# Transposes of probabilities and input by 32x32 squares on VectorE and a trip over DRAM, and bulk transfers issued by ScalarE

## What was changed

VectorE's transpose turns each 32x32 square of a tile in place; the squares then have to change places among the four bands of 32 partitions. SyncE writes them to a scratch in DRAM, one transfer for each band in pieces of 32 values (128 bytes), and reads them back in rows of 128 values. This replaces TensorE's transposes of the probabilities in all rows (steps TP, PW, PR, PH, PL) and of the input in all rows but the first (TV, TW, TR, TH, TL). The buffer of probabilities becomes double. The lo part of every second hidden unit moves from VectorE to GpSimd. The loads of x and of the residual, and the stores, are issued by ScalarE; SyncE issues the gates' and the squares' transfers, in the common order. The order of work is written anew throughout (not shown), and four small buffers of the choice of experts now share space.

```diff
-        prob = sb("prob", [P, S])
+        prob = sb("prob", [P, 2, S])
...
+        square_dram = nc.dram_tensor("square_scratch", (4, S // SQUARE, SQUARE, BANDS, SQUARE), F32,
+                                     kind="Internal").ap()
...
+            def squares_out(of, tiles, slot, into):
+
+                for a in range(BANDS):
+                    band = slice(a * SQUARE, (a + 1) * SQUARE)
+                    to = square_dram[slot, 0:tiles * BANDS, :, a].rearrange("g i k -> i g k")
+                    sp.dma_start(to, of[band].rearrange("i (g k) -> i g k", k=SQUARE)).then_inc(into, 16)
+
+            def squares_back(to, tiles, slot, into):
+
+                of = square_dram[slot, 0:tiles * BANDS].rearrange("(g b) i a k -> (b i) g (a k)", b=BANDS)
+                sp.dma_start(to.rearrange("p (g s) -> p g s", s=P), of).then_inc(into, 16)
+
+            def input_out(r, h):
+                sp.wait_ge(x_squares, 2 * (r - 1) + h + 1)
+                squares_out(xp_half(h), NT, 2 + h, x_left[h])
+
+            def input_back(r, h):
+                sp.wait_ge(x_left[h], 16 * BANDS * r)
+                squares_back(xp_half(h), NT, 2 + h, x_back[h])
+
+            def prob_out(r, i):
+                sp.wait_ge(p_squares, NT * r + i + 1)
+                squares_out(prob[:, i % 2, 0:(i + 1) * P], i + 1, i % 2, p_left[i % 2])
+
+            def prob_back(r, i):
+                sp.wait_ge(p_left[i % 2], 16 * BANDS * (HALF * r + i // 2 + 1))
+                squares_back(prob[:, i % 2, 0:(i + 1) * P], i + 1, i % 2, p_back[i % 2])
...
-            for r in range(NB):
-                for u in range(4):
-                    next_gates(r, u)
-                if r:
-                    store(r - 1, 3)
-                    for k in (2, 0, 1, 3):
-                        next_residual(r - 1, k)
-                for u in range(4, 12):
-                    next_gates(r, u)
-                if r + 1 < NB:
-                    write_gates(r + 1)
-                for u in range(12, 16):
-                    next_gates(r, u)
-                if r + 2 < NB:
-                    sp.wait_ge(sum_lo, 4 * (r + 2))
-                    load_ahead(r + 2, slice(0, NT), xp_in)
-                for k in (2, 0, 1):
-                    store(r, k)
-            store(NB - 1, 3)
+            for step in WORK:
+                kind = step[0]
+                if kind == "GW":
+                    write_gates(step[1])
+                elif kind == "GS":
+                    next_gates(*step[1:])
+                elif kind == "TW":
+                    input_out(*step[1:])
+                elif kind == "TR":
+                    input_back(*step[1:])
+                elif kind == "PW":
+                    prob_out(*step[1:])
+                elif kind == "PR":
+                    prob_back(*step[1:])
...
+            def odd_unit_low(r, u):
+
+                pool.wait_ge(h_high, NU * r + u + 1)
+                nc.gpsimd.tensor_tensor(h_lo[:, 1], hid[:, 1], h_hi[:, 1].bitcast(F32),
+                                        ALU.subtract).then_inc(h_low_odd, 1)
...
-                elif kind == "PT":
-                    i, j = job[2:]
-                    n = min(4, i + 1 - 4 * j)
-                    ins = copy(pt_hi[:, 4 * j:4 * j + n].rearrange("p a b -> p (a b)"), bank[:, 0:n * P])
...
+            def round_turned(r, h):
+                act.wait_ge(x_back[h], 16 * r)
+                copy(halves_of(xt_hi, r, h), turned_half(h)).then_inc(xt_high, 1)
+
+            def round_prob(r, i):
+                n = NT * r + i
+                act.wait_ge(p_back[i % 2], 16 * (HALF * r + i // 2 + 1))
+                if n:
+                    act.wait_ge(attended, n)
+                copy(pt_hi[:, 0:i + 1].rearrange("p a b -> p (a b)"), prob[:, i % 2, 0:(i + 1) * P]).then_inc(p_high, 1)
...
+            def store(r, k):
+
+                wait_apart(act, x_updates, UPDATE_NUMBER["R", r, k], passed)
+                act.dma_start(one_row(out_rows, r)[:, 2 * k:2 * k + 2],
+                             xres[:, 2 * k:2 * k + 2]).then_inc(stored[k], 16)
+
+            def next_residual(r, k):
+
+                wait_apart(act, stored[k], 16 * r, passed)
+                pair = slice(2 * k, 2 * k + 2)
+                act.dma_start(xres[:, pair], one_row(rows, r)[:, pair]).then_inc(xres_in[k], 16)
+
+            def load_row(r):
+                act.wait_ge(sum_lo, 4 * r)
+                act.dma_start(xp[:], one_row(rows, r)).then_inc(xp_in, 16)
...
+            def turn_squares(r, h):
+                dve.wait_ge(xn_ready, NT * r + 4 * h + 4)
+                nc.vector.transpose(xp_half(h), xp_half(h)).then_inc(x_squares, 1)
+
+            def take_turned(r, h):
+
+                n, x_t = 2 * (r - 1) + h + 1, turned_half(h)
+                dve.wait_ge(xt_high, n)
+                nc.vector.tensor_tensor(halves_of(xt_lo, r, h), x_t, halves_of(xt_hi, r, h).bitcast(F32),
+                                        ALU.subtract).then_inc(xt_split, 1)
+                dve.wait_ge(xt_split, n)
+                nc.vector.tensor_tensor(x_t[:, 1], x_t[:, 1], x_t[:, 0], ALU.subtract).then_inc(xt_low, 1)
+
+            def turn_prob(r, i):
+                dve.wait_ge(prob_scaled, NT * r + i + 1)
+                part = prob[:, i % 2, 0:(i + 1) * P]
+                nc.vector.transpose(part, part).then_inc(p_squares, 1)
+
+            def prob_low(r, i):
+                dve.wait_ge(p_high, NT * r + i + 1)
+                flat = lambda a: a[:, 0:i + 1].rearrange("p a b -> p (a b)")
+                nc.vector.tensor_tensor(flat(pt_lo), prob[:, i % 2, 0:(i + 1) * P], flat(pt_hi).bitcast(F32),
+                                        ALU.subtract).then_inc(p_low, 1)
...
-                elif kind == "PT":
-                    i, j = job[2:]
-                    pe.wait_ge(prob_scaled, NT * r + i + 1)
-                    for m in range(min(4, i + 1 - 4 * j)):
-                        kt = 4 * j + m
-                        ins = nc.tensor.transpose(bank[:, m * P:(m + 1) * P],
...
-                pe.wait_ge(ring_free, max(job_done("PT", r, i, j) for j in range(i // 4 + 1)))
+                pe.wait_ge(p_low, NT * r + i + 1)
```

More of the change, by code:

```diff
@@ L51 @@
[L51 to L54, removed]
+S0 E0 FL2 I0 Z0 TP0 FL1 S1 FH4 FL3 S2 E1 P01 P06 FL4 P02 PW0 W0 I1 Z1 XL+ PR0 P05 U0 O0 H0 P07 TP1 L0 P03 PW1 PH0 U1
@@ new lines @@
+Y0 GS4 H1 U2 PL0 E2 S3 L1 I2 Z2 PR1 P04 J0 D0 H2 TP2 A0 PH1 P11 U3 L2 D1 K1 M+04 PL1 E3 M+48 GS5 I3 GS6 N+0 P16 H3
+W1 Z3 PW2 D2 P12 GS7 P15 A1 U4 PR2 N+1 TP3 P17 PW3 PH2 TV+0 PL2 H4 S4 O1 L3 D3 P13 TW+0 L4 PR3 E4 U5 I4 H5 Y1 A2 N+3
+L5 D4 GS8 U6 P14 TR+0 J1 Z4 TP4 N+2 D5 H6 P21 TV+1 K2 PH3 PW4 L6 S5 TW+1 PL3 TH+0 TL+0 P26 PR4 D6 W2 E5 I5 Z5 U7 GS9
+H7 L7 P22 U8 TP5 A3 H8 PH4 GS10 S6 P25 TR+1 PW5 P27 PL4 L8 O2 E6 PR5 D7 TH+1 Y2 P23 GS11 U9 U10 H9 TL+1 GS12 D8 V+3
+V+1 I6 H10 L9 GS13 P24 F+ V+7 J2 Z6 V+4 TP6 A4 V+6 U11 L10 V+2 V+5 V+0 D9 P31 K3 C+0 D10 P36 H11 PH5 P32 C+1 L11 C+2
@@ L55 @@
+C+3 U12 S7 W3 H12 P35 P37 PW6 FH+2 FH+1 L12 O3 D11 PL5 Y3 D12 P34 GS14 FL+2 FL+1 FH+3 P33 E7 FL+3 FH+4 FL+4 U13 PR6
+G+ I7 U14 GS15 H13 L13 Q+1 XL++ A5 H14 PH6 J3 Z7 GW+ U15 D13 GS+0 GS+1 H15 GS+2 L14 TP7 PL6 Q+0 L15 PW7 D14 R2 D15
+A6 GS+3 R0 R1 RS2 RS0 RS1
 """
 ROW = """
-Q3 P01 K0 M+04 Q2 P06 P02 W0 S0 E0 U0 H0 P05 I0 A-7 N+0 Z0 L0 O0 R-3 PT00 S1 P03 P07 U1 E1 Y0 I1 U2 T+0 H1 Z1 L1 D0
-H2 A0 P04 J0 PT10 S2 N+1 D1 E2 L2 I2 P11 M+48 K1 V+0 A1 T+1 Z2 P16 W1 U3 D2 P12 U4 PT20 H3 H4 L3 P15 S3 O1 V+2 N+2
@@ L59 @@
[L59 to L63, removed]
+M+04 S0 M+48 P01 PR-7 K0 E0 I0 Q3 P06 W0 Z0 PH-7 TP0 P02 S1 PW0 P05 U0 PL-7 S2 O0 P07 P03 U1 E1 H0 I1 GS4 L0 PR0 Y0
@@ new lines @@
+A-7 D0 Z1 P04 TP1 H1 N+0 L1 PH0 U2 R-3 J0 PL0 N+1 E2 GS5 TV+0 PW1 I2 Q2 P11 GS6 H2 L2 U3 Z2 TP2 D1 S3 K1 A0 PR1 P16
+H3 N+2 PH1 PL1 D2 P12 W1 U4 P15 E3 O1 N+3 H4 TW+0 TV+1 L3 D3 A1 P13 I3 PW2 Z3 L4 TR+0 U5 GS7 TP3 P17 Y1 H5 S4 TH+0
+L5 D4 PR2 PH2 P14 U6 TW+1 J1 D5 P21 H6 PL2 E4 L6 U7 PW3 A2 I4 K2 TR+1 GS8 PR3 TL+0 GS9 Z4 TP4 S5 H7 TH+1 PH3 D6 P22
+L7 U8 P26 D7 W2 GS10 PL3 PW4 E5 RS-3 P27 GS11 TL+1 I5 P25 H8 O2 F+ V+1 GS12 V+0 L8 A3 Y2 PR4 P23 U9 Z5 V+4 TP5 V+3
+P24 U10 H9 V+7 D8 GS13 L9 J2 PH4 H10 PL4 L10 XR3 V+5 V+2 V+6 D9 C+0 P31 C+1 C+2 U11 S6 K3 XR2 P36 FH+2 W3 PW5 H11
@@ L64 @@
+D10 L11 P32 P35 A4 E6 GS14 U12 C+3 H12 P37 O3 PR5 I6 Z6 XR0 XR1 L12 Y3 D11 P33 TP6 U13 G+ P34 FL+2 GS15 PH5 FH+1
+FH+3 FH+4 FL+1 H13 PW6 GW+ PR6 PL5 D12 FL+3 FL+4 XL++ S7 L13 E7 J3 U14 A5 GS+0 I7 GS+1 U15 H14 Z7 L14 TP7 D13 H15
+GS+2 Q+1 PW7 L15 PH6 D14 R2 PL6 GS+3 Q+0 D15 R0 R1 RS2 A6 RS1 RS0
 """
@@ L80, in pieces @@
         elif 0 <= at < NB:
-            if kind in ("M", "P", "PT"):
+            if kind in ("M", "P"):
                 work.append((kind, at, int(number[0]), int(number[1])))
@@ L88, in later_row @@
 def later_row(r):
-    return pieces(ROW, r) if r + 1 < NB else pieces(ROW + "A7 R3", r)
+    return pieces(ROW, r) if r + 1 < NB else pieces(ROW + "PR7 PH7 PL7 A7 R3 RS3", r)
 START = pieces(FRONT, 0)
@@ L98 @@
```

(143 more changed lines are left out.)

35 lines of the change are left out of this document (8 added, 27 removed).

## The program it belongs to

```python
xn = layernorm(x)
q, k, v = xn @ Wq, xn @ Wk, xn @ Wv
attn = softmax(where(causal, q @ k.T / sqrt(256), -inf)) @ v
p = sigmoid(xn @ expert_sel.T)                     # 16 experts
val, idx = top_k(p, 4);  gate = val / val.sum() * route_scale
ffn = sum over chosen e of gate[e] * (relu(xn @ keys[e]) @ values[e])   # keys[e]: 256 x 64
out = x + attn + ffn
```

## Where the time went without the edit

| | |
|---|---|
| time, median of 3 runs | 1416.64 us (1411.58 to 1420.23) |
| profiled execution | 1417.62 us, its span 1415.5 us |
| TensorE busy | 1383.3 us, 98% |
| VectorE busy | 1093.7 us, 77% |
| ScalarE busy | 718.4 us, 51% |
| GpSimd busy | 55.1 us, 4% |
| chain that ended last | 93% TensorE, 3% VectorE, 2% DMA |
| DMA | 123.19 MB, 87 GB/s mean |
| granted TensorE clock | 0.995 |

### Its profile

The page is one execution under the profiler, slowest core; times in us unless marked ns, Lnnn a source line. Parts: engine busy times, 40 slices in busy tenths (PEclk is TensorE's granted clock), DMA queues, the critical chain, the costliest instruction groups (busy, mean ns, idle before and its releaser), DMA issues.

```text
span 1415.5 us, 25554 instructions
## 1 busy us (share of the span) xinstructions
PE 1383.3 (98%) x9307; PEld 1281.7 (91%) x9307; DVE 1093.7 (77%) x2658; ACT 718.4 (51%) x1548; POOL 55.1 (4%) x51
## 2 busy tenths in 40 slices
PE   5799999999999999999999999999999999999998
PEld 4698999999999999999999999999998999999997
DVE  7777878787787877878787787877878778787764
ACT  5355545545455545555455554555555455555543
POOL 6100000000000000000000000000000000000000
PEclk9899999999999999999999999999999999999999
DMA  4313314132231332314223141332313322141230
GB/s 144 101 46 96 98 43 142 53 107 86 68 119 46 107 104 85 98 32 132 78 93 97 55 134 46 107 97 88 96 37 108 104 89 93 41 144 58 74 108 31
DMA packets 97436, 123.19 MB, mean 87 GB/s; under 512 B 11040, under 2 KB 64288, under 8 KB 97312
## 3 DMA queue, kind: packets, MB, share of 16 engines
q1 hardware_dynamic: 97312, 121.56, 27.2%
HBM read 103.69 MB, written 17.83 MB: 86 GB/s over the span
## 4 chain that ended last, share of the span: by engine, by line
PE 93%; DVE 3%; DMA 2%; SPq 1%; issue 1%; ACT 0%; POOL 0%; DVEq 0%
PE ps L841 9%; PE ps L843 9%; PE ps L842 9%; PE ps_acc L994 8%; PE ps_acc L990 8%; PE ps_acc L992 8%; PE ps L969 7%; PE ps L970 7%; PE ps L971 7%; PE ps_acc L925 5%; PE ps_acc L926 5%; PE ps_acc L927 5%; PE ps L873 4%; DMA xp<-in_x 2%; PE ps L866 2%; SPq L393 1%
## 5 line engine op out<-in xcount | busy, mean ns | idle before, releaser
L990 PE MATMUL ps_acc<-dn_hi,h_hi 128*128 128x256 f32 x1024 | 293.7, 287 | 2.9 <-DVE h_lo L733 2.9
L994 PE MATMUL ps_acc<-dn_hi,h_lo 128*128 128x256 f32 x1024 | 290.1, 283 | 0.0
L992 PE MATMUL ps_acc<-dn_lo,h_hi 128*128 128x256 f32 x1024 | 289.7, 283 | 0.0
L537 ACT ACTIVATE prob<-ps,neg_max 128x128 f32<-128x128 f32 (+7 forms) x128 | 95.1, 743 | 248.8 <-DVE neg_max L756 248.0
L990 PEld LDWEIGHTS ps_acc<-dn_hi,h_hi 128*128 128x128 f32 x1024 | 195.3, 191 | 9.6 <-DVE h_lo L733 3.5
L992 PEld LDWEIGHTS ps_acc<-dn_lo,h_hi 128*128 128x128 f32 x1024 | 195.5, 191 | 6.1
L994 PEld LDWEIGHTS ps_acc<-dn_hi,h_lo 128*128 128x128 f32 x1024 | 195.5, 191 | 0.0
L733 DVE TENSOR_TENSOR h_lo<-hid,h_hi 128x512 fp32r<-128x512 f32 x256 | 175.5, 685 | 5.5 <-ACT h_hi L508 1.8
L508 ACT ACTIVATE h_hi<-hid 128x512 fp32r<-128x512 f32 x256 | 158.7, 628 | 37.2 <-DVE hid L727 33.6
L925 PE MATMUL ps_acc<-v_hi,pt_hi 128*128 128x256 f32 x576 | 163.9, 285 | 1.7 <-DVE pt_lo L673 1.7
L927 PE MATMUL ps_acc<-v_hi,pt_lo 128*128 128x256 f32 x576 | 162.8, 283 | 0.0
(11 more groups left out here) (124 smaller groups left out, 3086.0 us busy)
## 6 DMA issues: line engine op xcount, KB each, us to landing
gates<-gate_scratch SPq DMA_DIRECT2D x512, 128.0 KB, 2.9
xres<-in_x SPq DMA_DIRECT2D x64, 256.0 KB, 4.5
out<-xres SPq DMA_DIRECT2D x64, 256.0 KB, 5.1
xp<-in_x SPq DMA_DIRECT2D x15, 1024.0 KB, 6.4
xres<-in_keys SPq DMA_DIRECT2D x1, 1024.0 KB, 8.2
gate_scratch<-gate_t SPq DMA_DIRECT2D x16, 64.0 KB, 1.6
xp<-in_x SPq DMA_DIRECT2D x1, 768.0 KB, 4.8
hid<-in_values SPq DMA_DIRECT2D x1, 512.0 KB, 9.2
```

Of the source, the lines that this page charges most:

```text
L990: nc.tensor.matmul(to, hi, dn_hi[:, hc], start=opens and t == 0, stop=False, skip_group_check=True)
L992: nc.tensor.matmul(to, hi, dn_lo[:, hc], start=False, stop=False, skip_group_check=True)
L994: ins = nc.tensor.matmul(to, lo, dn_hi[:, hc], start=False, stop=closes, skip_group_check=True)
```

## Forecast, written ahead of the run

TensorE, busy 98% of the span, was taken as the bound: removing 816 transposes (about 90 us) gives a floor of about 1329 us, plus 20 to 25 us for stalls and tail; likeliest 1350 us, 8 in 10 between 1318 and 1490.

## Timing with the edit

Change in run time: -2.4%.

The change made the kernel faster: 1381.62 us (median of 4 runs, 1377.04 to 1384.25) against 1415.31 us for the kernel before beside it, a ratio of 0.9756 with a 95% interval of 0.9714 to 0.9799. The forecast was 1350 us with a range of 1318 to 1490 us.

What follows compares the result with a forecast made beforehand.

Steps and rivals of the forecast that it cites:

- the floor: Whole kernel: time after some 90 us of TensorE transposes leave the path, before stalls and tail: about 1329 us.
- way to the other side: DMA engines: at 35 ns per small packet a row needs 97 us, attention waits, about 1550 us; slower overall 0.35.
- stalls and this tail: Waits on the DRAM way of probabilities, including the last row, which has nothing to cover it: 20 to 25 us added.
- in most places: Order of work: leaves room for a probability tile's DRAM way, about 12 us in place of 2, except the last row.

## Looking back

### Why the prediction was right in its direction and 32 us too low

The forecast was faster, 1350 us; the measured time is 1381.6 us, inside the range of 1318 to 1490 us. **The main cause of the measured outcome:** taking 816 transposes off TensorE gave 90 us, and waiting for probabilities on their way over DRAM took some 56 us back, more than half of that through one tile. With that trip left out the kernel took 1325.1 us.

*What the removal is worth: right.* The forecast priced 816 transposes at about 0.11 us each, from four that took 0.45 us, as 90 us, and the floor as 1329 us. Counted at the usual pace, the median distance from one start to the next for a matmul's number of columns, TensorE's matmuls went from 1372.0 to 1282.2 us, 89.8 less, and the kernel without the trip of the probabilities stands at 1325.1 us. The mean length of one transpose would have promised 2.5 times as much, as matmul records overlap; only the distance of their starts is time on the path:

```profile
L873 PE MATMUL ps<-ident,prob 128*128 128x128 f32 x576 | 91.5, 272 | 2.1 <-ACT prob L544 2.0
```

*Load of the DMA engines: near.* Forecast: about 80% busy, with some 10 ns for each small packet beside its bytes, an estimate for which it gave no row. Measured: 70%, and 13 ns in all for a packet of 128 bytes. The forecast's way to the other side, 35 ns and more for such a packet and a time of 1550 us, failed on this price.

*VectorE: right in size, partly by luck, and its weight missed.* Forecast near 85%, measured 84%. The new transposes took 136 us (98.7 for probabilities, 37.3 for the input), near the forecast's 9 us per row. But the forecast counted the move of every second lo part to GpSimd as 5.5 us of VectorE per row, 88 in all; with those parts back on VectorE it was busy only 27.3 us longer, as some of its operations run longer beside GpSimd. Savings elsewhere that the forecast did not count, some 46 us (1093.7 before + 136.0 - 1183.7 with those parts back), made up for it. And the move had no weight in the forecast's sum: with those parts back the kernel took 1414.4 us, as TensorE then waited 42.4 us for lo parts. VectorE stood at 84% of the span both times, so the average did not show this: the lo part came late at one place of each row.

*The step that was too small: "I add 20 to 25 us for stalls and this tail".* It was about 56 us. In the profiled executions the sum is -89.8 for the matmuls at the usual pace, +40.3 for gaps that begin at the full clock (67.1 - 26.8), +11.2 for time lost at half clock (16.6 - 5.4) and +4.4 ahead of the first and behind the last matmul start, together -33.9, the difference of the spans (1381.5 - 1415.5) up to rounding. Ahead of the first one TensorE now waits 11.7 us for normalised input where it waited 7.6 us for a weight.

The added time came from two things. The first is the room in the order. The forecast had 12 us for the way of a tile over DRAM and said that the order leaves this room "in most places". The length was nearly right: the largest tile of each row (tile 7, all eight 128x128 squares of the last block of queries) took 13.1 us (median) from its first write to its rounding, and 17.0 us from the end of its scaling to its attention. But for this tile the order had no room. Its attention began within 0.1 us of its lo part in the median row. ScalarE, which rounds it, waited for it, and behind it in ScalarE's order stood the copy of a sum that a product of the next row needs: 1.5 to 3 us of TensorE in ten of the 16 rows, 21.9 us in all. Tiles 4 and 5 took longer, 26 and 25 us, where the order gave them the time. With only tile 7's trip left out the kernel took 1346.2 us, 35.4 us less; with its rounding moved behind that copy it took 1387.2 us, since attention then waited instead. Leaving the trip out also took its traffic away, but the second run did not: the late arrival is the cause, and not the order of these two steps. At the end of the last row, where the forecast expected a stall, attention waited 8 us for the same tile.

Why it came late the trace shows in part, by comparing rows. The forecast took 0.60 us for each issue by SyncE, which the median issue of such a write bears out (0.57 us). But in the first 14 rows a load of x, 1 MB, went out about 4 us before this tile was ready; while it was on the engines one of the tile's four writes took 1.5 to 4.0 us to issue, and the four together 5.2 us (median). In the 15th row, without such a load, the way took 15.2 us and no product waited; in the last row it took 14.1 us. By these rows about 14 us are the tile's own way, and 2 to 3 us come from traffic that meets it, about as much as the waits. A kernel with the load of x at another place was not run, so this part is read from the trace and not tested.

The second thing is the clock, which the forecast left out. After the 8 us at the end of the last row the 24 matmuls of attention were busy 5.05 us at a granted clock of 0.69 on average over their stretch, where the kernel before had 3.13 us at 1.00. Four of the gaps in the middle (2.1 to 3.0 us) were followed by a stretch at half clock (1.2 GHz); three others of 2.1 to 2.3 us were not. Without the probabilities' trip the time lost at half clock fell from 16.6 to 2.5 us.

*Left open:* what the input's trip costs by itself. No wait of TensorE ended on it directly, and with that trip alone in place TensorE lost 23.0 us beyond its usual pace (2.5 + 20.5) where the kernel before lost 32.2. How much its small packets lengthen the way of the probabilities is not shown.

### What to carry to other kernels

Work taken off a full engine is worth the distance of its instructions' starts, and the new route has to be checked tile by tile: each tile's latency against the room that the order leaves it, on the engine that waits in order, with what else is on the DMA engines when it sets out, and not the mean load of the queues. A gap on TensorE can cost twice, once as the wait and once as matmuls at half clock behind it. When a change adds work to the engine that feeds the full one, look for what can leave that engine at the same time: here that relief decided between a gain of 2.4% and 0.2%, in an order of work written for it.

### What the hardware showed that was not expected

Small packets are cheap. By the packet records of the trace a packet of 128 bytes took 13 ns (median of 417,792), one of 512 bytes 27 ns, of 1 KB 46 ns and of 2 KB 86 ns: about 8 ns and then 1.2 ns for each 32 bytes, so 128-byte pieces run at about half the rate of 512-byte ones (here the 128-byte packets are the writes to DRAM, most of the 512-byte ones the reads back). The Trainium skill ("DMA: Bandwidth & Descriptors", section "Why small descriptors are slow (HBM only)") gives a fixed overhead of about 3 cycles for each packet beside one cycle for each 32 bytes. This trace agrees in form, with an overhead worth about 7 such steps.

The issue of a transfer grew little with its pieces, 0.43 us for a write of 128 pieces and 0.57 us for one of 1024 (medians), and much with what was on the DMA engines: with the load of x in flight a write of 1024 pieces took up to 4.01 us, and in the last row none took over 0.63 us.

Some operations of VectorE ran longer beside GpSimd. The lo part of a sum took 946 ns in the change and 706 ns in the kernel with GpSimd's subtractions taken away:

```profile
L778 DVE TENSOR_TENSOR ts_lo<-xp,ts_hi 128x512 fp32r<-128x512 f32 x64 | 58.2, 946 | 0.2 <-ACT ts_hi L565 0.2
```

```profile
L776 DVE TENSOR_TENSOR ts_lo<-xp,ts_hi 128x512 fp32r<-128x512 f32 x64 | 42.8, 706 | 0.0
```

In the change's trace the 64 fall into two kinds: 14 that ran mostly beside one of GpSimd's subtractions took 1778 ns, the 50 others 713 ns. What the order of starts decides is seen where two of VectorE's operations meet the same subtraction:

```profile
526.84 0.95 DVE L815 TENSOR_TENSOR pt_lo<-prob,pt_hi 128x768 fp32r<-128x768 f32 x1
526.93 2.00 POOL L551 TENSOR_TENSOR h_lo<-hid,h_hi 128x512 fp32r<-128x512 f32 x1 [6.46 <-ACT h_hi L565]
527.71 2.38 DVE L778 TENSOR_TENSOR ts_lo<-xp,ts_hi 128x512 fp32r<-128x512 f32 x2
```

The lo part that started 0.09 us before GpSimd kept its usual 0.95 us and GpSimd took 2.00 us in place of 1.3; the first of the two that followed took 1.78 us (2.38 us with the second) and ended 0.55 us after it. Normalising, with one tile of 256 columns and two values for each partition, was slowed too: 518 ns in the change, 401 ns without GpSimd's subtractions; and so was the gating of 512 columns in SBUF, 794 and 680 ns. Operations that read from PSUM (687 and 684 ns for the gating of 512 columns with and without GpSimd's subtractions) and the transposes (1244 ns both times) did not change. The Trainium skill ("SBUF — State Buffer", section "SBUF: two separate sides") says that VectorE and GpSimd share a pair of ports as an exclusive lock, which a VectorE operation with two inputs in SBUF, or in a two-port mode, needs, and that whichever starts first holds it for the whole instruction. This run agrees: the lo parts above read two tiles of SBUF, and of each pair the one that started second took longer.
